# Bias matmuls in row groups, 64-row weight matmuls in pairs, and another order of the stages in the last layer of a graph network

## The diff under test

The bias of the edge weights was added by one bf16 matmul of 128 rows and 256 columns behind each weight matmul. It is now put down first, by one bf16 matmul of 32 rows and 512 columns for each of the two banks, the two on different rows of the array; the weight matmuls add to it. In the last layer the bias was a row of the weight matrix; it is now put down in the same way, and a weight matmul contracts over 64 rows instead of 128, two tiles of edges at a time on the two halves of the array's rows. The hidden layer of that pass is written as 128 x 256 instead of 64 x 512. In the last layer the stages' order and delays change as well, on SyncE, ScalarE, TensorE and VectorE. The making of the bias rows on GpSimd, beside layer 0, is on 1024 columns instead of 256; two memsets of each hidden buffer on VectorE go.

```diff
 # SyncE
-                if p == 1 or p == L3:
+                if p == 1:
                     stages += [(load_m6, 1, None)]
+                elif p == L3:
+                    stages += [(load_m6, 2, None)]
...
 # ScalarE, last layer
-                s.activation(h3[h][0:EH, :], ps_h1[0:EH, :], ACT.Relu).then_inc(h3_ready, 1)
-            half_steps(act, [(hots_apart(L3), 0, 0), (relu3, 2, None), (copy_y(L3), 10, 0), (hots(L3), 1, 0), (store_y(L3), 11, 0)])
+                s.activation(h3[h][:, 0:CH // 2], ps_h1[:, 0:CH // 2], ACT.Relu).then_inc(h3_ready, 1)
+            half_steps(act, [(relu3, 2, None), (hots_apart(L3), 0, 0), (copy_y(L3), 12, 0), (hots(L3), 1, 0), (store_y(L3), 13, 0)])
...
 # TensorE
+                def biases(h, n):
+                    for k in range(2):
+                        rows = slice(k * 32, (k + 1) * 32)
+                        te.matmul(ps_w[h][:, k * CH:(k + 1) * CH], ones_rows[rows, :], bias_rows[rows, n, :], start=True, stop=False)
...
+                    biases(h, 0)
                     for k in range(TPC):
-                        o = ps_w[h][:, k * W:(k + 1) * W]
-                        te.matmul(o, hb[q][:, k * P:(k + 1) * P], kw3_sb[:, :], start=True, stop=False)
-                        last = te.matmul(o, ones_rows[:, :], kb3_rows[:, :], start=False, stop=True)
+                        last = te.matmul(ps_w[h][:, k * W:(k + 1) * W], hb[q][:, k * P:(k + 1) * P], kw3_sb[:, :],
+                                         start=False, stop=k % 2 == 1)
...
 # hidden3
-                    te.matmul(ps_h1, w1_sb[:, KD:2 * KD], m6[h], start=True, stop=True).then_inc(h3ps_ready, 1)
+                    pe.nop(nofuse=True)
+                    for k in range(2):
+                        last = te.matmul(ps_h1[k * EH:(k + 1) * EH, 0:CH // 2], w1_sb[:, KD:KD + EH],
+                                         m6[h][:, k * CH // 2:(k + 1) * CH // 2], start=True, stop=True)
+                    last.then_inc(h3ps_ready, 1)
...
 # weights3
-                    for k in range(TPC):
-                        last = te.matmul(ps_w[h][:, k * W:(k + 1) * W], h3[h][:, k * P:(k + 1) * P], l3w2_sb[:, :],
-                                         start=True, stop=True)
+                    biases(h, 1)
+                    for k in range(2):
+                        for n in range(2):
+                            rows = slice(n * EH, (n + 1) * EH)
+                            last = te.matmul(ps_w[h][:, n * CH + k * W:n * CH + (k + 1) * W], h3[h][rows, k * P:(k + 1) * P],
+                                             l3w2_sb[rows, :], start=False, stop=k == 1)
...
-                    half_steps(pe, [(hidden3, 1, None), (weights3, 2, None), (gather, 0, 0), (turn_out, 8, 0), (turn_in, 6, 1)])
+                    half_steps(pe, [(hidden3, 2, None), (weights3, 3, None), (gather, 2, 0), (turn_out, 10, 0), (turn_in, 8, 1)])
...
 # VectorE: the last layer had the order of the branch hots_by_act before
+                elif p == L3:
+                    half_steps(dve, [(scale, 4, None), (pick, 2, None), (message, 4, None), (scan, 8, 1)])
                 elif hots_by_act(p):
                     half_steps(dve, [(scale, 2, None), (pick, 0, None), (message, 2, None), (scan, 6, 1)])
```

More of the change, by code:

```diff
@@ L144, in gnn_resnorm @@
 def gnn_resnorm(nc, x, x_rep, src_t, src_p, dst_row, dst_next_row, dst_before_row, src_row, dst_last, dst_after, tile_last, dst_tile, node_no, ef16, ef6, w_attn, w_msg,
-                w1, kw2, kb2, kw3, kb3, l3w2, node_w, node_b, eps, consts, out):
+                w1, kw2, kb2, kw3, biases, l3w2, node_w, node_b, eps, consts, out):
     f32, bf16, f16, i32, u8 = mybir.dt.float32, mybir.dt.bfloat16, mybir.dt.float16, mybir.dt.int32, mybir.dt.uint8
@@ L184, in gnn_resnorm @@
         spare = sb("spare", [1, SW])
-        row_ones = sb("row_ones", [P, 1])
+        part_rows = sb("part_rows", [P, 3])
         places = sb("places", [P, GROUP], i32)
@@ L207, in gnn_resnorm @@
         l3w2_sb = sb("l3w2_sb", [P, W])
-        kb3_rows = sb("kb3_rows", [P, W], bf16)
+        bias_rows = sb("bias_rows", [P, 2, 2 * W], bf16)
         ones_rows = sb("ones_rows", [P, P], bf16)
@@ L268, in gnn_resnorm @@
         keep_h = within(extra + 4 * T + T // 2, T // 4).bitcast(u8)
-        kb3_f, kb3_r = within(extra + 5 * T, W), within(extra + 5 * T + W, W)
-        kb3_h, kb3_m, kb3_q = (within(extra + 5 * T + 2 * W + k * W // 2, W // 2).bitcast(bf16) for k in range(3))
+        bias_f, bias_r = within(extra + 5 * T, 4 * W), within(extra + 5 * T + 4 * W, 4 * W)
+        bias_p = [within(extra + 5 * T + 8 * W + k * 2 * W, 2 * W).bitcast(bf16) for k in range(3)]
+        assert extra + 5 * T + 14 * W <= 41 * 1024
         near = within(extra, HI * P).bitcast(i32).rearrange("p (h e) -> p h e", h=HI)
@@ L371, in gnn_resnorm @@
         w_free = sem("w_free")
-        bias_rows = sem("bias_rows")
         z_ready, zt_ready, zt_copied, dense_ready = sem("z_ready"), sem("zt_ready"), sem("zt_copied"), sem("dense_ready")
@@ L429, in load_others @@
                     sp.dma_start(w1_f[:, :], w1).then_inc(loaded, 16)
-                    sp.dma_start(kb3_f, kb3.partition_broadcast(P)).then_inc(loaded, 16)
+                    sp.dma_start(bias_f, biases.partition_broadcast(P)).then_inc(loaded, 16)
                 if c == 2:
@@ L598, in side @@
                 if c == 9:
[L599 to L602, removed]
+                    done(g.tensor_copy(bias_p[0], bias_f))
+                    done(g.tensor_tensor(bias_r, bias_f, bias_p[0], ALU.subtract))
+                    done(g.tensor_copy(bias_p[1], bias_r))
+                    done(g.tensor_tensor(bias_r, bias_r, bias_p[1], ALU.subtract))
                 if c == 10:
[L604 to L611, removed]
+                    done(g.tensor_copy(bias_p[2], bias_r))
+                    done(g.tensor_tensor(part_rows[:, :], ident[:, 0:3], ident[:, 32:35], ALU.add))
+                    for k in range(3):
+                        done(g.tensor_scalar(bias_p[k], bias_p[k], part_rows[:, k:k + 1], None, ALU.mult))
+                    done(g.tensor_tensor(bias_p[0], bias_p[0], bias_p[1], ALU.add))
+                    done(g.tensor_tensor(bias_rows[:, :, :].rearrange("p n w -> p (n w)"), bias_p[0], bias_p[2], ALU.add))
+                    done(g.tensor_copy(ones_rows[:, :], ones[:, :]))
                     pool.sem_inc(consts_made, 1)
@@ L820, in _ @@
             act.wait_ge(nodes_ready, L3)
-            act.wait_ge(bias_rows, 1)
             def relu3(s_, h, b, r):
@@ L991, in _ @@
                 else:
-                    pe.wait_ge(bias_rows, 1)
-                    half_steps(pe, [(hidden3, 1, None), (weights3, 2, None), (gather, 0, 0), (turn_out, 8, 0), (turn_in, 6, 1)])
+                    half_steps(pe, [(hidden3, 2, None), (weights3, 3, None), (gather, 2, 0), (turn_out, 10, 0), (turn_in, 8, 1)])
                 pe.wait_ge(lmv_ready, p)
@@ L1218, in _ @@
             for p in range(1, PHASES):
[L1219 to L1223, removed]
                 done(v.tensor_copy(xs_r, nodes[:, :]))
@@ L1447 @@
         'kw2': a['L1_gnn_kW2'], 'kb2': a['L1_gnn_kb2'].reshape(KD, 1),
-        'kw3': outer_first(a['L1_gnn_kW3']), 'kb3': outer_first(a['L1_gnn_kb3']),
-        'l3w2': full(outer_first(with_bias(a['L3_gnn_W2'], a['L3_gnn_b2']))),
+        'kw3': outer_first(a['L1_gnn_kW3']),
+        'biases': np.concatenate([np.tile(outer_first(a[k]), 2) for k in ('L1_gnn_kb3', 'L3_gnn_b2')]),
+        'l3w2': np.tile(outer_first(a['L3_gnn_W2']), (P // EH, 1)),
         'node_w': node_w, 'node_b': node_b, 'eps': eps, 'consts': consts,
```

## What the kernel has to compute

```python
# layer 1: gelu MLP 6 -> 128 -> 128 -> 256, used in four passes
w = (gelu(gelu(edge_attr @ kW1 + kb1) @ kW2 + kb2) @ kW3 + kb3).reshape(-1, 16, 16)
for i in range(4):
    msg = jnp.einsum('ei,eio->eo', nodes[src], w)
    agg = jax.ops.segment_sum(msg, dst, num_segments=n)
    nodes = gelu(agg * inv_deg + nodes @ root_W[i] + root_b[i])
# layer 3: relu MLP 6 -> 64 -> 256, one pass
w = (relu(efeat @ W1 + b1) @ W2 + b2).reshape(E, 16, 16)
msg = jnp.einsum('ei,eio->eo', h[src], w)
agg = jax.ops.segment_sum(msg, dst, num_segments=N)
```

## The kernel as it stood

| what | value |
|---|---|
| time, median of 3 runs | 7181.15 us (7175.34 to 7183.57) |
| profiled execution: its time | 7179.62 us |
| profiled execution: its span | 7177.8 us |
| TensorE matmul busy | 5735.2 us (80%) |
| VectorE busy | 6147.0 us (86%) |
| GpSimd busy | 4973.6 us (69%) |
| ScalarE busy | 3082.0 us (43%) |
| granted TensorE clock, mean | 0.917 |

### Its profile

The page is one execution under the profiler, slowest core; times in us unless marked ns, Lnnn a source line. Parts: engine busy times, 40 slices in busy tenths (PEclk is TensorE's granted clock), DMA queues, the critical chain, the costliest instruction groups (busy, mean ns, idle before and its releaser), DMA issues. The chain is left out here.

```text
span 7177.8 us, 148829 instructions
## 1 busy us (share of the span) xinstructions
PE 5735.2 (80%) x41705; PEld 4142.3 (58%) x41705; DVE 6147.0 (86%) x7354; ACT 3082.0 (43%) x5027; POOL 4973.6 (69%) x4763
## 2 busy tenths in 40 slices
PE   5677667766774799997999799979987868768886
PEld 3333333333332466665888588768866757746664
DVE  8999999999998777776999699879977868767886
ACT  4566666666664233333444344444430000045553
POOL 8877777777776566666777677777776767756665
PEclk8888888898887899998999899989998989989998
DMA  4444444444445333333544354444533323312221
GB/s 131 130 153 152 153 157 156 154 154 152 156 156 153 78 100 98 100 98 81 117 117 113 83 117 117 103 94 117 117 92 56 66 47 65 63 33 44 44 44 32
DMA packets 830636, 752.14 MB, mean 105 GB/s; under 512 B 311020, under 2 KB 575747, under 8 KB 830304
## 3 DMA queue, kind: packets, MB, share of 16 engines
q1 hardware_dynamic: 451696, 346.83, 19.2%
q10 hardware_dynamic: 239904, 314.25, 12.5%
q0 software_dynamic: 138960, 90.12, 9.4%
HBM read 429.71 MB, written 320.93 MB: 105 GB/s over the span
## 5 line engine op out<-in xcount | busy, mean ns | idle before, releaser
L663 POOL DMA_INDIRECT xg<-node_table,idx x3264 | 3119.1, 956 | 1384.9 <-issue 884.8
L965 PE MATMUL psum<-kw_sb,arena 128*128 128x256 f32 x6528 | 1820.8, 381 | 0.0
L917 PE MATMUL psum<-arena 128*128 128x144 bf16 x22032 | 1512.0, 227 | 223.0 <-DVE arena L1239 165.0
L917 PEld LDWEIGHTS psum<-arena 128*128 128x128 bf16 x22032 | 1418.0, 98 | 358.5 <-issue 164.9
L1282 DVE TENSOR_REDUCE arena<-arena 128x64 f32<-128x1024 f32 x1020 | 1233.4, 1209 | 207.8 <-PE psum L935 207.5
L1273 DVE TENSOR_TENSOR arena<-psum,xg 128x1024 f32<-128x1024 f32 x1020 | 1237.0, 1213 | 178.9 <-PE psum L966 94.9
L965 PEld LDWEIGHTS psum<-kw_sb,arena 128*128 128x128 f32 x6528 | 1003.6, 191 | 387.7 <-issue 98.8
L544 POOL DMA_INDIRECT xg<-in_x_rep,idx x816 | 918.1, 1125 | 243.6 <-issue 200.1
L1110 DVE TENSOR_TENSOR_SCAN arena<-arena 128x512 f32<-128x512 f32 x816 | 1022.3, 1313 | 33.5 <-POOL arena L555 33.4
L770 ACT ACTIVATE arena<-arena,con 128x384 bf16<-128x384 f16 x1224 | 663.4, 604 | 811.2 <-DMA arena<-src_key 810.5
L852 PE MATMUL psum<-arena,wa_sb 128*128 128x512 f32 x816 | 593.9, 869 | 519.0 <-DVE arena L1086 505.2
(11 more groups left out here) (202 smaller groups left out, 6423.3 us busy)
## 6 DMA issues: line engine op xcount, KB each, us to landing
softmax_sums<-arena ACTq DMA_DIRECT2D x204, 1024.0 KB, 5.8
arena<-edge_hidden SPq DMA_DIRECT2D x612, 256.0 KB
arena<-start_mask SPq DMA_DIRECT2D x204, 256.0 KB, 4.0
xg<-node_table,idx POOLq DMA_INDIRECT x3264
edge_hidden<-arena ACTq DMA_DIRECT2D x204, 256.0 KB
running_sums<-arena ACTq DMA_DIRECT2D x714, 64.0 KB
arena<-src_key SPq DMA_DIRECT2D x408, 96.0 KB
arena<-src_key SPq DMA_DIRECT2D x204, 160.0 KB
```

The costliest lines, as they stand in the source:

```text
L663: pool.indirect_dma_start(xg3[:, b, k * F:(k + 1) * F], None, tables[p], bass.IndirectOffsetOnAxis(ap=idx3[:, b, k:k + 1], axis=0)).then_i ...
L917: last = te.matmul(ps_g(p, b, k), hot[b][:, (j * m + k) * P:(j * m + k + 1) * P], xs[part][:, j * GF:(j + 1) * GF], start=(j == 0 and part ...
L965: te.matmul(o, hb[q][:, k * P:(k + 1) * P], kw3_sb[:, :], start=True, stop=False)
```

## On the chip

The kernel now needs 0.75% less time.

| | before | after |
|---|---|---|
| time, median of 4 runs | 7179.44 us | 7123.05 us |
| ratio | | 0.9925 (95% interval 0.9913 to 0.9937) |
| span of the profiled execution | 7177.8 us | 7120.9 us |

A forecast was written before the change was run, and what follows sets the result against it. It took TensorE to bound the first edge-weight pass, GpSimd's gathers the next three and, after the change, the last layer. Sum: 7181 - 35 - 5 - 115 = 7026 us, between 6985 and 7105.

The forecast's parts named there:

- The first pass: First edge-weight pass, TensorE full: overlapping bias pairs save 0.44 us a step, 45 us in 102 steps, 35 counted.
- its price of 0.11 us: TensorE's bias matmul of 256 columns costs 0.11 us from start to start; eight a step, 0.88 us.
- The next three passes: Second to fourth edge-weight passes: five gathers, 6.3 us, keep the step of 6.25 us; only 5 us gained in all.
- The last layer: Last layer's pass: step falls from 7.58 us to GpSimd's floor of 6.3; up to 131 us gained, 115 counted.
- two reasons in the order: Last layer: keys asked for a half step earlier against their use; hidden layer made a half step before use.
- The strongest way to slower: Pairs fail to overlap, weight loads stop TensorE's stream: 0.3 us more in 408 steps, last layer gains nothing; 7300 us; slower 0.06.

## Afterwards

### Why the prediction was wrong

The direction was right, and the time, 7026 us with a range from 6985 to 7105, was not: 7123 us came.

**The main cause of the outcome.** The kernel gained 121.3 us in the last layer, by a new order of the stages and lighter matmuls, and gave back 56.9 us in the four edge-weight passes, because matmuls on 32 rows stand between matmuls on 128 rows there, and 11.7 us in layer 0; the 4 us left over are not explained. With the bias on 128 rows and all else as changed, the four passes went back to their old times (852.6 us from the first to the last hidden matmul of the first, 699 us for each of the others), and the kernel took 0.985 of the time before instead of 0.9925.

**The first pass: the step that failed.** The prediction took the bias of a half step from 0.44 us to 0.22, if two matmuls of 512 columns on different rows overlap, and so 0.44 us off a step; of the 45 us that this makes in the pass it counted 35. The pass became 18.7 us longer instead (some 15 us in three further kernels with the pair). The two do overlap: with both on the same rows the pass grew by 0.21 us a half step, the columns of one. But the price of a row group is not its columns. From start to start the timeline of the changed kernel has 0.09 us before the pair, 0.32 us for it and 0.10 us behind the first weight matmul: 0.51 us, more than the four matmuls that it replaced. With the bias left out the pass fell by 0.52 us a half step. The Trainium skill says on its page "TensorEngine Tiling (Array Packing)", section Key Properties: "Changing tiling mode (not just tile) drains the TensorE". The trace agrees in that the engine is late at each switch, by 0.09, 0.11 (0.32 less the 0.21 of the columns) and 0.10 us a half step; it shows loads in the open for the last two, and for the first no cause.

The trace of the kernel before already showed it. Its hidden matmul has 63 rows of 512 columns; it held the engine for 0.31 us instead of 0.21, and the 128-row matmul behind it took 0.54 us where its twin took 0.43. The prediction read its price of 0.11 us from a bias matmul between two others of 128 rows, a place where there was nothing to switch.

**The next three passes: the floor was right, and it was not the only one.** The prediction said that the gathers, five at 1.25 us, keep the step at 6.25 us whatever TensorE saves. Without any bias the passes indeed took 700 us each, with TensorE idle for a tenth of the time. But TensorE was full as well, so that a gain there could bring nothing and a loss had to show: 6.38 us a step, 12 to 13 us a pass, nearly the 14 us that 0.07 us (0.51 less 0.44) make in 204 half steps, and 38.2 us in all, where -5 was forecast.

**The last layer: right in size and in its end.** Forecast were 115 us, and 121.3 came; the step went from 7.58 to 6.33 us, and what sets it is the pace of the gathers. ScalarE's waiting for the keys went from 295 us to 7. Both parts were needed: with the old matmuls in the new order the pass took 767.6 us, with the new matmuls in the old order 815.4 us, against 726.0 with both and 847.3 before. So the order alone brought some 80 us and the new matmuls alone some 32; these two shares compare different chips, on which the kernel before differed by 12 to 18 us. The prediction did not say how much each would bring; the order alone left TensorE, busy for 0.95 of a step of 6.76 us, nearly full. It named two reasons in the order, the keys asked for earlier and the hidden layer made ahead of its use; the runs changed both together, and how much is due to each stays open.

**Layer 0: a term that was missing.** The bias rows are made on 1024 columns instead of 256, on GpSimd, ahead of a product that VectorE waits for. The prediction put it at nothing. The first edge-weight pass started 11.7 us later; with the rows made on 512 columns it started 3.3 us later.

**The strongest way to slower** was priced at 7300 us with a full 0.3 us of work more a step and no gain in the last layer. Of its conditions one came, loads that stand in the open, and the change of rows cost 0.15 us a step in the first pass (8.42 to 8.57); the other two did not: the pairs overlapped, and the last layer gained.

### What to carry to other kernels

A matmul on a part of the rows is priced with its neighbours: look in the trace for one that already changes between row counts, and read from start to start what it and the matmul behind it cost. Row groups paid here where many follow each other in the same grouping, as in the last layer, whose eight records of a half step took 1.07 us on 64 rows instead of 1.83 on 128; a single short pair between full matmuls gave its gain away at its two edges. Where two engines are both full, relieving one brought nothing and burdening it cost at once, so both floors belong in the sum; and work moved into a prologue is on the path if it stands in a queue that the bottleneck waits for.

### What the runs showed of the hardware that had not been expected

In these traces the load of a stationary operand runs under the matmul before it when both are on 128 rows, with bf16 behind fp32 (a record of 512 fp32 columns handed over to it after 0.43 us) and with fp32 behind bf16 (512 columns, after 0.21 or 0.22). Where the row count changes from 128 to 32 and back, the record ahead hands over 0.09 us late, the 32-row pair 0.11 and the first 128-row record behind it 0.10; a lone matmul on 63 rows handed over 0.10 us late, and the 128-row record behind it 0.11. Two 32-row matmuls of 512 columns on different rows started together in the records and cost the columns of one; the Trainium skill, page "TensorE: Matmul & The Clock Gate", section "Measured speedup vs the span model", has parallel tiles cost about one matmul, and the 0.21 us more with both on the same rows agree.
